# Cross attention scores in groups of 32 rows, self attention one head at a time, in an eight-core decoder kernel

## Chip, cores and metric

The kernel runs on the eight cores of one Trainium2 chip. Each core computes one of the eight sequences by itself; nothing is exchanged between cores. The metric is the device time in microseconds of the slowest core.

## What is computed

A two-layer pre-norm decoder on x of 256 x 128 per core, with a context of 64 x 128. Cut to what matters here (`ln` is the layer norm without gains):

```python
x = x + mixer(ln(x))                       # state space mixer, "m"
x = x + cross(ln(x), ctx)                  # L0_xattn, "x0": 16 heads of 8, 64 keys, biases on q, k, v, o
x = x + ffn_moe(ln(x))                     # L0_ffn: self attention "s0" (16 heads of 4, 256 keys), then 8 experts, top 2
x = x + gqa(ln(x))                         # L1_attn, "s1": rms norm, 16 query heads of 8, 4 kv heads, 256 keys
x = x + cross_rope(ln(x), ctx)             # L1_xattn, "x1": 16 query heads, 4 kv heads, 64 keys, rotary
x = x + gelu_mlp(ln(x))                    # L1_ffn, "f"

# each attention:
scores = einsum('bhqd,bhkd->bhqk', q, k) * scale
attn = softmax(scores, axis=-1)
ctx = einsum('bhqk,bhkd->bhqd', attn, v)
```

## The kernel before

Every tensor of a core stays on chip after one load. The queries make two tiles (T = 2) of 128 rows. Each engine has one program, written by hand in order; semaphores (`PerLayer` counters) join them. The order of the program is therefore the order of the work on each engine, and an instruction that waits holds everything behind it on that engine.

**Cross attention** (`cross(L)` on each engine, layers x0 and x1). TensorE (`pe`) transposes x, projects the queries, and makes scores twice: once by query in bf16 (L1235, four matmuls 128 x 512) for the row maxima, which VectorE (`dve`) takes (L915, one reduction of 128 x 1024 per tile), and once by key in f32 (`scores`, L1240). For the latter the keys stand in `kall`, 128 rows x 16 heads x 64 keys, where each head's block is zero outside of its own 8 rows; a matmul takes two heads, all 128 rows and 128 queries, 16 of them a layer. The negated maxima are transposed (L1245, with `identb`, the identity in bf16), copied to `negmaxT` and added into the same PSUM by matmuls with a 0/1 pattern `headsel` (`less_maxima`, L1250). ScalarE (`act`) takes four exponentials of 128 x 512 (L619). `sums` (L1261) multiplies the probabilities with the pattern `denpat` to get denominators, spread over each head's rows; `values` (L1272) multiplies with `vx`. VectorE takes two reciprocals of 128 x 128 (L921), two products (L926), and `projected` (L1279) follows.

**Self attention** (`attention(L)`, s0 and s1). Each of q and k is split in three bf16 parts, which stand in rows: W = 32 rows a head in s0 (four heads in 128 rows), W = 64 in s1 (two heads). The keys `kz` are padded with zeros to 128 rows, one 256-column block a head (`key_block`, L976 and L633 copy them from PSUM; the zeros come from POOL, L520). `scores_by_query` (L1357) makes 512 columns (two heads) a matmul, VectorE reduces them to maxima (L986 two heads, L992 four heads at a time) into `qs`, `pair_with_maxima` and `with_maxima` (L1367, L1377) transpose the queries again with their maxima in an extra row, a copy makes `QM`, `scores_by_key` (L1395) gives the shifted scores, ScalarE the exponentials (L687, 16 of 128 x 512 a layer), `values` (L1408) the outputs with the denominator in an extra column. `values` writes 32 output partitions per matmul, four heads beside each other, in f32. A trailing part transposes (L1417), normalises (L1013 to L1016), transposes back (L1485), copies (L712), and projects (L1492 or L1547).

POOL (`pool`, GpSimd) does the root of the variance (L443), constants, zeroing (L475) and `kall` (`context_keys`, L471). `keep_busy(n)` (L1100) issues matmuls on ones that nobody reads. The last feed-forward layer is L1552 to L1564 on TensorE.

Of the kernel before, what the change touches and what calls it, by code (L numbers as in the profile page):

```python
# [16 lines left out]
H = 16  # L17
# [19 lines left out]


# [10 lines left out]
MID_COLS = [("wc", 128), ("wout", 128), ("headmask", H), ("denpat", 64), ("x0bk", 1),  # L49
# [29 lines left out]
def decoder(nc, x_in, ctx_in, params_in, early_in, mid_in, late_in, later_in, rows_in, later_rows_in, w1_in, w2_in, b2_in, fw1_in, fw2_in, out):  # L79
    with ExitStack() as stack:  # L80
# [74 lines left out]
        headsel = sb("headsel", [16, H, C], BF16)  # L155
# [4 lines left out]
        vx = {L: sb(f"vx_{L}", [128, 4, 64]) for L in ("x0", "x1")}  # L160
# [20 lines left out]
        kz = {L: sb(f"kz_{L}", [128, SELF[L]["kv"], S], BF16) for L in SELF}  # L181
# [35 lines left out]
        headsel_ready, vx_blank = sem("headsel_ready"), sem("vx_blank")  # L217
# [45 lines left out]
        a_filled = PerLayer("a_filled", ATT, counts(T, 5 * T))  # L263
        max_ready = PerLayer("max_ready", ATT, counts(T, 5 * T))
        maxT_filled = PerLayer("maxT_filled", ATT, counts(T, 5))
        maxT_ready = PerLayer("maxT_ready", ATT, counts(T, 5))
# [3 lines left out]
        o_ready = PerLayer("o_ready", CR, T)  # L270
# [10 lines left out]
        kz_ready = PerLayer("kz_ready", SE, 2)  # L281
        by_row_ready = PerLayer("by_row_ready", SE, {"s0": 9, "s1": 6})
# [5 lines left out]
        den_filled = PerLayer("den_filled", CR, T)  # L288
# [41 lines left out]
        def key_block(L, a, half):  # L330

            W, HB, KG = SELF[L]["W"], SELF[L]["HB"], SELF[L]["KG"]
            groups = slice(KG // 2 * half, KG // 2 * half + KG // 2)
            view = kz[L][W * a:W * a + W, :, :].rearrange("p (g a) s -> p g a s", a=HB)
            src = bankb(SELF_K[L])[W * a:W * a + W, 0:KG * S].rearrange("p (g s) -> p g s", s=S)
            return view[:, groups, a, :], src[:, groups, :]
# [5 lines left out]
        def queries_with_maxima(L, q, pair=None):  # L342

            n = SELF[L]["QG"] // 4
            if pair is not None:
                of = pair_rows(L, pair)
                return QM[L][of, pair if n == 2 else 0, :], bankb(pair_bank(L, pair))[of, 0:S]
            return QM[L][:, n * q:n * q + n, :].rearrange("p g s -> p (g s)"), bankb(SELF_M)[:, 0:n * S]
# [5 lines left out]
        def pair_rows(L, pair):  # L354

            return slice(64 * pair, 64 * pair + 64) if SELF[L]["HB"] == QH else slice(0, 128)

        def pair_bank(L, pair):

            return SELF_M if SELF[L]["HB"] == QH else (SELF_M, SELF_Q[2])[pair]  # L360

        def score_step(q, u):


            n = 4 * q + u
            kc, pair = (u % 2, u // 2) if q == 0 else (u // 2, u % 2)
            return kc, pair, SELF_S[n % 2] if n < LATE_S else (2, 3, *SELF_S)[(n - LATE_S) % 4]

        def maxima_done(q, t):

            return T * (q + 1) + t + 1

        def cross_values(L, a):

            v = vx[L][64 * a:64 * a + 64, :, 8 * a:8 * a + 8]
            return bass.AP(v.tensor, v.offset, [v.ap[0], [16 + 32, 2], [64, 4], [1, 8]])
# [10 lines left out]
        MAXB, DENB, OB = (0, 2), (0, 2), (1, 3)  # L387
        BUSY = 2
        LATE_S = 10
        SELF_K, SELF_Q = {"s0": 6, "s1": 4}, (3, 5, 6)  # L390
        SELF_S, SELF_M = (4, 5), 7
        SELF_O, SELF_OQ, SELF_OT = (6, 0), (1, 2, 3), (7, 4)
# [26 lines left out]
        def _(pool):  # L419
# [73 lines left out]
            pool.memset(own_states(0, 1), 1.0).then_inc(mixer_blank, 1)  # L493
            mixer_deviation()
# [15 lines left out]
            normalised_residual("m", "bout")  # L510
            context_keys("x0")
            for L in CR:
                pool.memset(vx[L][:, :, :], 0.0).then_inc(vx_blank, 1)

# [41 lines left out]
        def _(act):  # L556
# [42 lines left out]
            def cross(L):  # L599
                transposed(L, xT)  # L600
                if L == "x0":
                    act.wait_ge(weights_summed, 3)
                    act.copy(wself[:, :], bank(0)[:, 0:384]).then_inc(weights_centred, 1)
                    act.activation(mlab[:, :], bank(0)[:, 448:449], ACT.Identity, bias=col("mlab")).then_inc(weights_centred, 1)
                    act.copy(wcross[:, 128:384], bank(1)[:, 0:256]).then_inc(weights_centred, 1)
# [6 lines left out]
                def maxima(t):  # L612
                    act.wait_ge(maxT_filled.sem, maxT_filled.at(L, t + 1))
                    act.copy(negmaxT[:, 128 * t:128 * t + 128], bankb(MAXB[t])[0:16, 0:128]).then_inc(maxT_ready.sem, 1)

                def probabilities(t, half):
                    n = 2 * t + half
                    act.wait_ge(s_filled.sem, s_filled.at(L, n + 1))
                    act.activation(cross_p(n), bank(4 + n), ACT.Exp, scale=CROSS_SCALE).then_inc(p_ready.sem, 1)  # L619

                maxima(0)
# [10 lines left out]
            def keys_by_row(L, a, half):  # L632
                act.copy(*key_block(L, a, half)).then_inc(by_row_ready.sem, 1)  # L633
# [1045 lines left out]
```

## Time and profile before

| | us |
|---|---|
| median of 3 runs | 129.82 (128.87 to 130.53) |
| the profiled execution | 131.24 |
| its slowest core (7), first to last instruction | 129.4 |
| its other seven cores | 125.2 to 127.0 |
| outside of the span (131.24 - 129.4) | 1.84 |

| stage, slowest core | from | to |
|---|---|---|
| mixer | 0 | 19.4 |
| cross x0 | 19.4 | 40.0 |
| self s0 | 40.0 | 65.3 |
| experts | 65.3 | 81.3 |
| self s1 | 81.3 | 105.4 |
| cross x1 | 105.4 | 120.1 |
| last feed-forward | 120.1 | 129.4 |

The page counts TensorE busy for 111.5 us (86%), VectorE for 72.5 (56%), ScalarE for 63.9 (49%), POOL for 35.3 (27%). A matmul's record is longer than what it adds to a stream of matmuls, since they overlap in the array; what one adds is read from start to start. An f32 matmul leaves two records, a transpose one.

### The profile page before, as it was taken

What the parts mean: (1) busy time and instruction counts of PE and PEld (TensorE: products, weight loads), DVE (VectorE), ACT (ScalarE), POOL (GpSimd) and SP (SyncE); (2) the same over time, 40 slices, a digit from 0 to 9 for tenths busy, and PEclk for the clock granted to TensorE, in tenths of its full rate; (3) what the DMA queues carried; (4) which work ended last, traced back from release to release, by engine and by line L of the source; (5) the groups of instructions that cost most, each with busy time, mean ns of one, the idle gap of its engine ahead of it and who ended that gap; (6) DMA issues with size and microseconds to landing.
All of it is one profiled execution on the core that took longest, in us unless ns stands there. A gap on an engine that the chain in (4) does not pass through costs nothing.

```text
span 129.4 us, 2347 instructions; the slowest of 8 cores (125.2 to 129.4 us)
## 1 busy us (share of the span) xinstructions
PE 111.5 (86%) x883; PEld 73.2 (57%) x883; DVE 72.5 (56%) x205; ACT 63.9 (49%) x153; POOL 35.3 (27%) x64
## 2 busy tenths in 40 slices
PE   5799849779997677999999999767999979998892
PEld 2266734458785322345689998533345357786392
DVE  0745846970055988772454735769992444607601
ACT  4035331404111599779557377187979322246080
POOL 5653666991002960000045500300000013000400
PEclk9999996797569999999999999999999999999999
DMA  4899992000000000000000000000000000000001
GB/s 114 168 287 316 340 327 103 0 0 0 0 5 0 3 3 0 0 0 5 0 0 0 0 5 0 0 3 0 5 0 0 0 5 0 0 0 5 0 0 41
DMA packets 2587, 5.61 MB, mean 43 GB/s; under 512 B 656, under 2 KB 1296, under 8 KB 2320
## 3 DMA queue, kind: packets, MB, share of 16 engines
q1 hardware_dynamic: 2432, 5.45, 14.2%
q8 instruction: 7, 0.11, 0.4%
q14 instruction: 4, 0.03, 0.1%
q10 hardware_dynamic: 144, 0.01, 0.1%
HBM read 5.33 MB, written 0.13 MB: 42 GB/s over the span
## 4 chain that ended last, share of the span: by engine, by line
PE 47%; DVE 19%; issue 15%; ACT 7%; POOL 6%; DMA 4%; POOLq 1%; SPq 0%; DVEq 0%; ACTq 0%
PE psum L1408 7%; PE psum L1395 6%; PE psum L1507 5%; PE psum L1519 5%; DVE identb L912 5%; PE psum L1240 4%; DMA early<-weights_early 4%; PE psum L1357 3%; ACT kz_s L633 3%; DVE qs_s L986 2%; POOL rstd L443 2%; PE psum L1557 2%; POOL kall_x L471 1%; PE psum L1564 1%; PE psum L1261 1%
## 5 line engine op out<-in xcount | busy, mean ns | idle before, releaser
L443 POOL TENSOR_TENSOR rstd<-veps,minus_half 128x2 f32<-128x2 f32 x5 | 3.5, 708 | 57.8 <-DVE veps L775 57.8
L687 ACT ACTIVATE P<-psum 128x512 f32<-128x512 f32 x32 | 17.6, 603 | 3.4 <-PE psum L1395 3.0
L1100 PE MATMUL psum<-busy 128*128 128x512 bf16 (+1 forms) x52 | 14.6, 392 | 1.3 <-POOL busy L477 1.3
L992 DVE TENSOR_REDUCE qs_s<-psum 128x4 bf16<-128x1024 f32 x12 | 14.4, 1226 | 1.0 <-PE psum L1357 1.0
L1240 PE MATMUL psum<-qT,kall_x 128*128 128x128 f32 x64 | 11.7, 325 | 0.0
L1357 PE MATMUL psum<-kz_s,QA_s 128*128 128x512 bf16 x32 | 9.9, 381 | 2.0 <-ACT kz_s L633 0.8
L1395 PE MATMUL psum<-QM_s,kz_s 128*128 128x256 bf16 (+1 forms) x64 | 10.7, 274 | 0.8 <-ACT QM_s L692 0.4
L921 DVE RECIPROCAL rden<-psum 128x128 f32<-128x128 f32 x4 | 3.7, 942 | 13.4 <-PE psum L1261 13.4
L1240 PEld LDWEIGHTS psum<-qT,kall_x 128*128 128x128 f32 x64 | 9.5, 220 | 1.4 <-ACT qT L610 0.2
L1408 PE MATMUL psum<-P,vp_s 128*32 128x256 f32 x128 | 9.4, 388 | 0.0
L1100 PEld LDWEIGHTS psum<-busy 128*128 128x128 bf16 x52 | 5.5, 116 | 6.5 <-issue 3.2
L1395 PEld LDWEIGHTS psum<-QM_s,kz_s 128*128 128x128 bf16 (+1 forms) x64 | 4.9, 97 | 7.4 <-DVE QM_s L979 1.6
L725 ACT ACTIVATE hid<-psum,later 128x256 f32<-128x256 f32 x16 | 6.7, 471 | 4.4 <-PE psum L1507 4.4
L546 POOL TENSOR_TENSOR lexp<-euler,lg 128x16 f32<-128x16 f32 x1 | 3.0, 3027 | 19.2 <-DVE lg L1029 19.2
L1519 PE MATMUL psum<-w,hid 128*128 128x128 f32 x64 | 8.3, 276 | 0.0
L1519 PEld LDWEIGHTS psum<-w,hid 128*128 128x128 f32 x64 | 8.0, 192 | 0.3
L1507 PE MATMUL psum<-mlaT,w 128*128 128x256 f32 x32 | 8.0, 382 | 0.0
L619 ACT ACTIVATE P<-psum 128x512 f32<-128x512 f32 x8 | 4.7, 593 | 6.0 <-PE psum L1250 6.0
L1065 DVE SCALAR_TENSOR_TENSOR x<-psum,gate,x 128x128 f32<-128x128 f32 x14 | 4.3, 346 | 4.2 <-PE psum L1519 3.9
L912 DVE CAST identb<-early 128x128 bf16<-128x128 f32 x1 | 6.3, 6252 | 0.0
L1507 PEld LDWEIGHTS psum<-mlaT,w 128*128 128x128 f32 x32 | 5.6, 191 | 0.5
L986 DVE TENSOR_REDUCE qs_s<-psum 128x2 bf16<-128x512 f32 x8 | 5.0, 691 | 1.1 <-PE psum L1357 1.1
(265 smaller groups left out, 212.9 us busy)
## 6 DMA issues: line engine op xcount, KB each, us to landing
w<-expert_w SPq DMA_DIRECT2D x2, 1024.0 KB, 12.3
fw<-mlp_w SPq DMA_DIRECT2D x2, 256.0 KB, 13.1
later<-weights_later SPq DMA_DIRECT2D x1, 487.0 KB, 10.3
later_rows<-bias_rows_later SPq DMA_DIRECT2D x1, 456.0 KB, 8.4
mid<-weights_mid SPq DMA_DIRECT2D x1, 424.5 KB, 6.5
late<-weights_late SPq DMA_DIRECT2D x1, 385.5 KB, 7.2
early<-weights_early SPq DMA_DIRECT2D x1, 370.0 KB, 4.8
rows<-bias_rows SPq DMA_DIRECT2D x1, 256.0 KB, 6.7
```

What stands on the lines that cost most here:

```text
L687: act.activation(P[:, h:h + 2, kc, :], bank(at).rearrange("p (h s) -> p h s", h=2), ACT.Exp, scale=A["scale"]).then_inc(p_ready.sem, 1)
L725: act.activation(hid[:, n, :], bank(e % 4)[:, f * S:f * S + S], ACT.Gelu, bias=col("b1")[:, n:n + 1]).then_inc(hid_ready, 1)
L912: dve.tensor_copy(identb[:, :], col("ident")).then_inc(identb_ready, 1)
L986: dve.tensor_reduce(qs[L][:, h:h + 2, 0], bank(2 * t + pair).rearrange("p (h c) -> p h c", c=S), AX.X, ALU.max, negate=True).then_inc(max_ ...
L992: dve.tensor_reduce(qs[L][:, h:h + QH, 0], psum[:, 2 * t:2 * t + 2, :].rearrange("p b (h c) -> p (b h) c", c=S), AX.X, ALU.max, negate=Tru ...
L1100: pe.matmul(bank(to)[:, 0:width], busy[:, 0:128], busy[:, 0:width], start=True, stop=True)
L1240: pe.matmul(bank(4 + 2 * t + g // 4)[:, g % 4 * 128:g % 4 * 128 + 128], flat(kall[L])[:, g * 128:g * 128 + 128], qT[:, t * 128:t * 128 + 1 ...
L1357: ins = pe.matmul(bank(2 * t + pair), QA[L][:, h // HB, t * 128:t * 128 + 128], kz[L][:, h % kv:h % kv + 2, :].rearrange("p h s -> p (h s) ...
L1395: ins = pe.matmul(bank(at)[:, i * S:i * S + S], kz[L][of, h % kv, kc * 128:kc * 128 + 128], QM[L][of, h // HB, :], start=True, stop=True)
L1408: ins = pe.matmul(bank(SELF_O[u])[32 * c:32 * c + 32, 0:S], vp[L][:, lo:lo + 32], P[:, QH * q + c, kc, :], start=(half == 0 and kc == 0), ...
L1507: ins = pe.matmul(bank(e % 4)[:, f * S:f * S + S], w1[:, n * 128:n * 128 + 128], mlaT[:, :], start=True, stop=True)
L1519: ins = pe.matmul(to, hid[:, n, t * 128:t * 128 + 128], w2[:, n * D:n * D + D], start=(f == 0), stop=(f == F - 1))
```

## The change

In words, part by part.

1. **Cross, scores.** `scores(g)` uses only the 32 rows in which its two heads live, and all 256 queries in one matmul: 8 matmuls a layer instead of 16, in four row groups that write four different banks. `headsel` becomes 128 x 2 x 128 with patterns in each row group, made by four POOL `is_equal` operations ahead of `context_keys("x0")`; `negmax` is spread to 128 columns, so its transpose and `negmaxT` have 128 rows; `less_maxima` stays at 16 matmuls a layer, now of 32 rows. An exponential reads 2 x 256 columns of two banks. The copy of the second tile's maxima goes from ScalarE to VectorE.
2. **Cross, denominators.** `sums`, `denpat` and the 128 x 128 reciprocals go. `vx` has 32 columns per pair of heads with a one beside each head's values. The output then has features and denominators in rows; for each tile it is copied (VectorE, 128 x 256), transposed to queries (two transposes), divided (a reciprocal of 128 x 16 and a product), transposed back, copied (ScalarE), projected. Between them stand `keep_busy` of 2 to 4.
3. **Self, keys.** `kz` and its zeroing go; `KA` holds the keys without padding: one copy of 128 x 512 on VectorE, and in s0 one more on ScalarE.
4. **Self, one head per unit.** `scores_by_query(h)` and `scores_by_key(h)` are two matmuls of 256 columns each on the head's own 32 or 64 rows, and rotate over three banks each; VectorE takes 16 reductions of 128 x 512 instead of four such and six of 128 x 1024; the maxima are transposed in six `GRANULES` of 2, 2, 4, 4, 2, 2 heads. The order on TensorE is rewritten. The last `values` are issued two heads at a time.
5. **Moved.** The `x1q` weights (L1212) and their copy (L605) go from x0 to the end of s0. The zeroing of `vx` goes from behind `context_keys` to POOL's start. The Gelu table is loaded inside of `cross("x1")`, behind the exponentials.

```diff
+GRANULES = ((0, 2), (2, 4), (4, 8), (8, 12), (12, 14), (14, 16))
...
             pool.memset(own_states(0, 1), 1.0).then_inc(mixer_blank, 1)
+            for L in CR:
+                mark(pool.memset(vx[L][:, :, :], 0.0))
+            pool.memset(negmax[:, :, :, :], 0.0).then_inc(negmax_blank, 1)
...
             normalised_residual("m", "bout")
+            for i in range(2):
+                for a in range(2):
+                    pool.tensor_scalar(headsel[:, i, 64 * a:64 * a + 64], col("headrow").broadcast_to([128, C]), float(2 * i + a), None,
+                                       ALU.is_equal).then_inc(headsel_ready, 1)
             context_keys("x0")
-            for L in CR:
-                pool.memset(vx[L][:, :, :], 0.0).then_inc(vx_blank, 1)
...
-            pool.tensor_copy(headsel[:, :, :], col("ident")[0:16, 0:16].unsqueeze(2).broadcast_to([16, H, C])).then_inc(headsel_ready, 1)
-            for L in SE:
-                blank(flat(kz[L]).bitcast(F32))
...
                 for t in range(T):
+                    dve.wait_ge(o_filled.sem, o_filled.at(L, t + 1))
+                    dve.tensor_copy(oX[:, t, :], bank(OB[t])[:, 0:S]).then_inc(ox_ready.sem, 1)
+                    dve.wait_ge(ox_by_query.sem, ox_by_query.at(L, t + 1))
+                    mark(dve.reciprocal(rcross[:, t, :], by_head_of(t)[:, :, DEN]))
+                    settle()
+                    dve.tensor_tensor(onX[:, t, :].rearrange("p (h d) -> p h d", d=8), by_head_of(t)[:, :, 0:8],
+                                      rcross[:, t, :].unsqueeze(2).broadcast_to([128, H, 8]), ALU.mult).then_inc(onX_ready.sem, 1)
...
-                def scores(t, g):
-                    pe.matmul(bank(4 + 2 * t + g // 4)[:, g % 4 * 128:g % 4 * 128 + 128], flat(kall[L])[:, g * 128:g * 128 + 128],
-                              qT[:, t * 128:t * 128 + 128], start=(g % 4 == 0), stop=False, skip_group_check=True)
+                def scores(g):
+                    j, i = g // 2, g % 2
+                    of = slice(32 * j, 32 * j + 32)
+                    to = bank(4 + j).rearrange("p (t i q) -> p t i q", t=T, i=2)[:, :, i, :]
+                    pe.matmul(to, flat(kall[L])[of, g * 128:g * 128 + 128], qT[of, :], start=(i == 0), stop=False, skip_group_check=True)
...
+                for i in range(2):
+                    for j in range(4):
+                        scores(2 * j + i)
+                transposed_maxima(0)
+                keep_busy(2, OB[0])
...
                 less_maxima(0, 0)
                 less_maxima(0, 1)
+                keep_busy(4, OB[0])
+                transposed_maxima(1)
...
                 less_maxima(1, 0)
+                values(0, 0)
                 less_maxima(1, 1)
                 values(0, 1)
+                keep_busy(4, OB[1])
+                by_query(0)
                 values(1, 0)
                 values(1, 1)
+                by_feature(0)
+                keep_busy(2, 7)
                 projected(0)
+                by_query(1)
+                keep_busy(4, 7)
+                by_feature(1)
+                keep_busy(2, 7)
                 projected(1)
...
+                def scores_by_query(h):
+                    of = head_rows(L, h)
+                    if h >= 3:
+                        pe.wait_ge(max_ready.sem, max_ready.at(L, h - 2))
                     for t in range(T):
+                        ins = pe.matmul(bank(SELF_A[h % 3])[:, t * S:t * S + S], QA[L][of, h // HB, t * 128:t * 128 + 128],
+                                        KA[L][of, h % kv // HB, :], start=True, stop=True)
+                    ins.then_inc(a_filled.sem, 1)
...
+                def scores_by_key(h):
+                    of = head_rows(L, h)
...
+                    if h >= 3:
+                        pe.wait_ge(p_ready.sem, p_ready.at(L, h - 2))
+                    for kc in range(2):
+                        ins = pe.matmul(bank(SELF_S[h % 3])[:, kc * S:kc * S + S], KA[L][of, h % kv // HB, kc * 128:kc * 128 + 128],
+                                        QM[L][of, h // HB, :], start=True, stop=True)
...
+                with_maxima(1)
+                scores_by_query(6)
+                copied(3)
+                scores_by_key(2)
+                scores_by_query(7)
+                scores_by_key(3)
...
+                scores_by_query(15)
+                scores_by_key(10)
+                with_maxima(4)
                 values(1, 1)
+                scores_by_key(11)
+                scores_by_key(12)
+                with_maxima(5)
+                scores_by_key(13)
                 values(2, 0)
+                scores_by_key(14)
+                scores_by_key(15)
                 values(2, 1)
...
+                values(3, 0, (0, 1))
+                values(3, 1, (0, 1))
+                values(3, 0, (2, 3))
+                values(3, 1, (2, 3))
+                if L == "s0":
+                    lo = LATE_AT["x1q"][0]
+                    pe.matmul(bank(QB)[:, 0:256], centre[:, :], late[:, lo:lo + 256], start=True, stop=True).then_inc(weights_summed, 1)
```

## Rows read from the trace of the kernel before

**Rows 1.** All cores: span, mean granted TensorE clock (1 is 2.4 GHz).
```profile
core 4: 127.0 us, clock 0.987
core 7: 129.4 us, clock 0.960
```

**Rows 2.** Core 7, windows: length, busy PE PEld DVE ACT POOL, PEclk, DMA.
```profile
30.00:37.70 7.70, 7.70 (x72) 6.39 (x75) 0.96 (x1) 2.02 (x5) 0.00 (x0) 0.56 0.01 2
...
45.90:62.30 16.40, 14.67 (x127) 5.98 (x127) 10.98 (x15) 14.75 (x28) 1.37 (x3) 1.00 0.01 1
87.00:102.40 15.40, 14.40 (x135) 6.48 (x133) 11.17 (x15) 12.16 (x24) 0.00 (x0) 1.00 0.01 1
110.00:119.50 9.50, 9.10 (x120) 7.27 (x120) 4.21 (x6) 4.27 (x8) 0.00 (x0) 1.00 0.01 2
...
122.50:129.00 6.50, 4.39 (x34) 3.93 (x34) 0.83 (x3) 2.69 (x10) 0.00 (x0) 1.00 0.07 20
```

**Rows 3.** Core 7, chain that ended last, in s1: start, length, what.
```profile
93.13 0.57 PE psum L1408 x8
94.46 0.22 PE psum L1395 x2
...
99.00 0.98 PE psum L1395 x8
99.98 1.00 PE psum L1408 x16
```

**Rows 4.** Core 7, timeline of mixer, x0, s0's start: start, busy, engine, line, shapes, idle.
```profile
6.27 0.60 POOL L497 TENSOR_SCALAR dskip_diag<-early,params 128x128 f32<-128x128 f32 x1
...
17.90 1.05 ACT L593 CAST kallb_x<-kall_x 128x1024 bf16<-128x1024 f32 x1 [2.68 <-POOL kall_x L471]
...
21.93 6.25 DVE L912 CAST identb<-early 128x128 bf16<-128x128 f32 x1
...
23.09 1.14 PE L1212 MATMUL psum<-late,centre 128*128 128x256 f32 x2
...
28.26 0.22 PE L1245 MATMUL psum<-identb,negmax 128*16 128x128 bf16 x1 [0.87 <-DVE negmax L915]
...
50.54 0.60 ACT L687 ACTIVATE P<-psum 128x512 f32<-128x512 f32 x1
```

**Rows 5.** Core 7, timeline of x1.
```profile
109.98 1.05 PE L1240 MATMUL psum<-qT,kall_x 128*128 128x128 f32 x8
...
112.25 0.60 ACT L619 ACTIVATE P<-psum 128x512 f32<-128x512 f32 x1 [0.71 <-PE psum L1250]
...
116.39 0.60 ACT L619 ACTIVATE P<-psum 128x512 f32<-128x512 f32 x1 [0.82 <-PE psum L1250]
...
119.56 0.49 DVE L791 TENSOR_TENSOR x<-psum,base 128x128 f32<-128x128 f32 x2 [0.46 <-PE psum L1279]
```

**Rows 6.** Core 0, timeline of PE: the mixer's matmuls in four row groups.
```profile
11.32 0.50 PE L1149 MATMUL psum<-driven,inject 32*128 32x128 f32 x8 [0.23 <-DVE lag_own L866]
```

**Rows 7.** Core 7, 45 to 62.4 us, groups by form: busy, mean ns, idle before.
```profile
L992 DVE TENSOR_REDUCE qs_s<-psum 128x4 bf16<-128x1024 f32 x6 | 7.3, 1227 | 1.0 <-PE psum L1357 1.0
...
L633 ACT COPY kz_s<-psum 32x512 bf16<-32x512 bf16 x6 | 3.5, 576 | 0.1
L986 DVE TENSOR_REDUCE qs_s<-psum 128x2 bf16<-128x512 f32 x4 | 2.5, 691 | 0.5 <-PE psum L1357 0.5
```

**Rows 8.** Core 7, timeline of the end of s1.
```profile
102.76 0.52 PE L1417 MATMUL psum<-early,oT 128*128 128x128 f32 x2
...
103.67 0.50 PE L1485 MATMUL psum<-early,on_s 128*128 128x128 f32 x2 [0.17 <-DVE on_s L1016]
...
104.04 0.44 ACT L712 COPY onT<-psum 128x128 f32<-128x128 f32 x2 [2.62 <-PE psum L1485]
104.45 0.68 PE L1547 MATMUL psum<-s1out,onT 128*128 128x128 f32 x4 [0.16 <-ACT onT L712]
105.01 0.49 DVE L791 TENSOR_TENSOR x<-psum,base 128x128 f32<-128x128 f32 x2 [1.22 <-PE psum L1547]
```

More of the change, by code:

```diff
@@ L338, in cross_p, with head_rows, granule @@
+        def head_rows(L, h):
+            W = SELF[L]["W"]
+            a = h % SELF[L]["HB"]
+            return slice(W * a, W * a + W)
         def cross_p(n):
             return P[:, n, :, :].rearrange("p a b -> p (a b)")
[L342 to L348, printed above, removed]
+        def granule(L, k):
+            lo, hi = GRANULES[k]
+            W, HB = SELF[L]["W"], SELF[L]["HB"]
+            each = min(HB, hi - lo)
+            first = W * (lo % HB)
+            return lo // HB, (hi - lo) // each, each, slice(first, first + W * each)
@@ L707, in attention @@
+                probabilities(3)
+                maxima(2)
+                for h in range(4, H):
+                    probabilities(h)
                 if L == "s0":
                     act.activation(table_carrier[:, :], zero[:, :], ACT.Gelu).then_inc(act_step, 1)
+                    act.wait_ge(weights_summed, 3)
+                    act.copy(wcross[:, 128:384], bank(QB)[:, 0:256]).then_inc(weights_centred, 1)
                 for t in range(T):
@@ L1210, in cross @@
                               skip_group_check=True).then_inc(weights_summed, 1)
-                    lo = LATE_AT["x1q"][0]
-                    pe.matmul(bank(1)[:, 0:256], centre[:, :], late[:, lo:lo + 256], start=True, stop=True).then_inc(weights_summed, 1)
                 if L == "x1":
@@ L1266, in values @@
+                    for i in range(2):
+                        for j in (2 * half, 2 * half + 1):
+                            of = slice(32 * j, 32 * j + 32)
+                            ins = pe.matmul(bank(4 + j)[:, t * S + i * 128:t * S + i * 128 + 128], headsel[of, i, :], negmaxT[of, t * 128:t * 128 + 128],
+                                            start=False, stop=True, skip_group_check=True)
+                    ins.then_inc(s_filled.sem, 1)
                 def values(t, half):
@@ L1286, in cross @@
-                maxima(0)
-                scores(0, 4)
-                scores(0, 5)
+                for i in range(2):
+                    for j in range(4):
+                        scores(2 * j + i)
+                transposed_maxima(0)
+                keep_busy(2, OB[0])
+                if L == "x0":
+                    pe.wait_ge(headsel_ready, 4)
+                pe.wait_ge(maxT_ready.sem, maxT_ready.at(L, 1))
                 less_maxima(0, 0)
-                scores(0, 6)
-                scores(0, 7)
@@ L1590 @@
                 lag[p, r, r - (R - 1 - phase[p])] = D
-    cross_rows = lambda w: w.reshape(2, 4, 2, 8, D).transpose(1, 0, 2, 3, 4).reshape(128, D)
     headmask = np.repeat(np.eye(H, dtype=f32), 8, axis=0)
-    denpat = np.zeros((2, C, 2, 2, 2, 8), f32)
-    for a in range(2):
-        for r in range(2):
-            denpat[a, :, r, r, a] = 1.0
     def self_rows(w, d):
```

420 lines of the change are left out of this document (170 added, 250 removed).

## Prediction

> **What bounds the kernel now.** I looked at the spans of all cores first [rows 1]. Core 7 has 129.4 us at a mean clock of 0.960, core 4 has 127.0 at 0.987. So the slowest core is slow by its clock, not by its work. The windows say where [rows 2]: from 30.0 to 37.7 core 7 ran at a mean of 0.56 of full clock, in the middle of x0. I count the 2.4 us between the two cores as the price of that fall.
>
> Second, the chain that ended last. From 91 to 102 us in s1 it hardly leaves TensorE [rows 3], and s0's later part looks the same. The windows agree [rows 2]: PE is busy for 14.4 of 15.4 us in s1's main part, VectorE 11.2, ScalarE 12.2. So both self attentions are bound by TensorE once they are running, and ScalarE and VectorE have some 3 us of room. In s0 the start is another matter: ScalarE copies padded key blocks, six of 0.58 us [rows 7], and TensorE waits for them.
>
> Third, the timelines of the crosses. In x1 PE is busy for 9.1 of 9.5 us [rows 2]; the first exponential starts at 112.25 and the fourth at 116.39 [rows 5], though one takes 0.60: between them TensorE makes scores. In x0 one thing more: the cast of `identb` takes 6.25 us, from 21.93 to 28.18, while POOL zeroes buffers, and the transpose of the maxima starts at 28.26, right behind it [rows 4].
>
> **The change part by part.** All times are on a core whose clock did not fall in x0's body, such as core 4; the clock comes last.
>
> *Scores of the crosses.* Eight records (four f32 matmuls of 128 columns) on all 128 rows take 1.05 us [rows 5]; the mixer's four on 32 rows each, in four row groups, take 0.50 for the same eight records [rows 6]. One record's tail of some 0.2 is in both, so four row groups add about 0.3 where four full ones add 0.85. The new scores are two such sets with twice the columns. Without any overlap they take what the old ones took, 32 records of 128 columns at 0.106 or 3.4 us, since half as many matmuls are twice as long; with the overlap of [rows 6] two times 0.6. These are the bounds, and I take 1.2, as [rows 6] is the same form.
>
> *x1.* The first exponential needs the first tile's maxima, a transpose and a copy, which are as late as before: 112.25 again. The other three then follow at 0.60, as no scores stand between: the fourth starts at 114.05 instead of 116.39, 2.3 us earlier. The tail gets longer. The steps, from starts at the end of s1, where the same kinds of steps stand [rows 8]: transpose to queries, divide, transpose back 0.91 (102.76 to 103.67), to the copy 0.37, to the projection 0.41, to the sum 0.56; in all 2.25 a tile, and ahead of it a copy of 128 x 256 of about 0.45 (the two of them at the end of s1 take 0.3 each for half the width). The second tile's first transpose is queued on TensorE behind the first tile's projection. Tile 0: values done about 114.1, copied 114.55, projection starts at 116.25. Tile 1: transpose at about 116.65, sum at 118.9, done 119.15 to 119.4. Before it was done at 119.56 + 0.49 = 120.05 [rows 5]. **x1: -0.7**, bounds -0.3 to -1.2 (the second if the tail's latencies are those of single instructions and not of pairs). The Gelu table (1.3 us) fits between the last exponential and the first copy of the tail, at 114.7 to 116.1; if it were late, the copy would be, by a few tenths.
>
> *x0.* As x1, and three things more. L1212 (1.14 us of PE [rows 4], about half at full clock) and its copy on ScalarE leave the path to the queries: -0.65. The `identb` cast: POOL zeroes 2.3 us less and has no `headsel` left at that place (1.1 us), so the cast ends some 3 us earlier and the maxima wait for the reductions alone; together with the 0.65 they are there about 1.6 us earlier. Against it: four POOL operations now stand ahead of `kall`. A POOL operation on 128 x 128 takes 0.60 [rows 4], so four of half the width take between 1.2 and 2.4 with a fixed part; I take 1.4. `kall` feeds the cast of `kallb`, 1.05 us of ScalarE [rows 4], and ScalarE's copy of x transposed is queued behind it. The zeroing of `vx` (0.56) no longer delays the sum of the mixer, so x is ready 1.2 us earlier, but that copy cannot start before about 20.4, against 19.9: +0.4, which is in the 1.6. From the first exponential on the stage is x1's: -0.7. **x0: -2.2**, bounds -1.2 to -3.0.
>
> *Self, s0 and s1.* What TensorE issues in one layer, by start to start [rows 3]: two matmuls of 256 columns 0.22, so 32 by query and 32 by key 6.9, as before (the padding cost no columns). `values` of four heads 0.50 when repeated (1.00 for two), 0.57 when it comes from scores, and eight score matmuls behind it take 0.98 instead of four times 0.22: a change of the tile shape costs 0.07 on the way in and 0.10 on the way out. In all a layer adds up to some 12.9 us before (6.9, eight `values` with five excursions 4.9, transposes 1.1); of 16.4 and 15.4 us [rows 2] TensorE then idles 3.5 in s0 and 2.5 in s1, at the start. Before there are five excursions, now the transposes of the maxima are excursions too (128 rows, where the scores have 32 or 64): 6 x 0.17 = +1.0. The last four heads' values go as four calls of two heads; each is at most a full f32 matmul of 256 columns, 0.43 (twice two records of 0.106 [rows 5]), at least half of 0.50: 1.0 to 1.7 instead of 1.0; I take +0.7. Waits of the finer units: 0.3. Added: 2.0 a layer.
>
> Taken off: neighbouring heads stand in different row groups and different banks, so their matmuls can run beside each other. [rows 6] shows a factor near 2.5 for single matmuls in four groups; here two in a row share a group, and only every second one meets another group. I take 1.5 in s0 (four groups): 6.9 to 4.6, -2.3; and 1.3 in s1 (two groups): -1.6. Bounds are no overlap at all, 0, and the full factor, -4.1 and -2.5 (where VectorE becomes the bound, see below).
>
> The start: in s0 the six key copies go and one stays, so the first exponential starts at about 48.8 instead of 50.54 [rows 4]; idle time of PE at the start shrinks from 3.5 to 2.1 us, -1.4. In s1 it goes from 2.5 to 2.1, -0.4. VectorE has 16 reductions of about 0.60 from start to start (0.69 each alone [rows 7]), 9.6 us, against four of 0.6 and six of 1.17, 9.4: no change, and it would allow s1's end 0.7 earlier than now, s0's 2.2 earlier, and no more. **s0: +2.0 - 2.3 - 1.4 = -1.7** (bounds +0.6 and -2.2). **s1: +2.0 - 1.6 - 0.4 = 0** (bounds +1.6 and -0.7). The moved weights matmul at s0's end takes the place of a `keep_busy`, while VectorE copies: nothing, or 0.1.
>
> Here the Trainium skill speaks against the change (TensorEngine Tiling, Key Properties: a change of the tiling mode drains the array). By that rule the 6 extra excursions are never free; the trace agrees, with 0.17 each. The same skill (TensorE: Matmul & The Clock Gate, Part 3) gives 3.07 times for four row tiles of K = 32 and 512 columns; with that figure as an estimate the scores of s0 would take 2.2 instead of 4.6.
>
> *Clock.* Core 7 paid for its fall in x0 (0.56 over 7.7 us [rows 2]) about 2.4 us against core 4 [rows 1]. Ahead of it TensorE had waited for the `identb` cast and then issued a few matmuls with pauses. After the change TensorE has less to do in a cross: in x1's 9.5 us its busy time of 9.1 [rows 2] shrinks by about 2.2 of scores and 1.7 of sums, so by some 40%, filled a little by `keep_busy`. A fall there is more likely on one of eight cores, but each costs less, as less is left to slow down: about 1.0 in a cross, and more if it lasts into what follows. I allow 2.0 for the slowest core.
>
> **The sum.** Undisturbed: -2.2 - 1.7 + 0 - 0.7 = -4.6. The profiled execution, 131.24, is a span of 129.4 and 1.84 outside of it. Its span less the fall is 127.0; 127.0 - 4.6 + 2.0 = 124.4, and with the 1.84 **126.2 us**. The median of the runs, 129.82, lies 1.4 under this execution and 1.0 above an undisturbed one (127.0 + 1.84 = 128.8), so runs before hold part of such a fall; after it I expect the allowance in the median run, and 126.2 stands for the median.
>
> **Rivals.**
> 1. *Row groups don't overlap* (the change does not do what it says). For it: the matmuls come in pairs on the same rows, and each unit has its own wait; [rows 6] is a case without either. The scores stay at 6.9 and s0 costs +0.6 and s1 +1.6; cross scores overlap still, as they are like [rows 6]. 128.8 - 2.9 + 2.2 + 2.0 = 130.1.
> 2. *The clock falls in x1's tail* and stays low through `keep_busy(44)` and the last feed-forward. This is the one that ends slower. For it: x1's tail is now a row of small steps with pauses from 114 to 119. Against it: the granted clock stayed at 1.00 there [rows 2]. Price: `keep_busy(44)`, 11 x 0.215 = 2.4 us, takes twice that and its end passes the arrival of xn by about 2.2; the feed-forward's matmuls, 4.0 of 4.39 busy [rows 2], add up to 4.0. 126.2 - 1.0 (part of the allowance) + 6.2 = 131.4, and 132.4 with a fall in x0 on the same core too. From a cost of 3.6 over the forecast on it makes the kernel slower than before.
> 3. *Full overlap*, at the factor of [rows 6]. TensorE stops being the bound in s0 and s1, VectorE's reductions are: -2.2 and -0.7, and few falls, as 1.0: 128.8 - 2.9 - 2.9 + 1.0 = 124.0.
>
> **How the numbers follow.** Forecast 0.50 (124.5 to 128.5), rival 1 0.18, rival 2 0.14, rival 3 0.18. A measurement of this kernel tells about 2% from no change, so faster means below 127.2 and slower above 132.4. Of the forecast's half, 0.36 lies below 127.2 and 0.14 above; rival 3 is faster; rival 1 is mostly the same, 0.05 slower; rival 2 gives 0.06 same and 0.08 slower. Faster 0.54, same 0.33, slower 0.13. The range takes rival 3's lower side and rivals 1 and 2 up to 131: 122.8 to 130.9.
>
> **What would show it.** Right: the four exponentials of x1 within 2.5 us; the `identb` cast under 3 us; s0's first exponential near 3 us after its first key copy; score matmuls by query of one head starting before the former head's are through. Wrong: score matmuls 0.108 apart everywhere (rival 1); PEclk under 1 after 112 us on the slowest core (rival 2); the copy of x transposed in x0 later than 21 us, if the four POOL operations are dearer than 0.6 each; a chain of waits in s0 that runs over ScalarE or VectorE.

## The result and the profile after

The changed kernel takes 138.02 us (median of 4 runs, 136.63 to 141.26), beside 130.1 us for the kernel before on the same chip: a ratio of 1.059, 95% interval 1.046 to 1.072. It is **slower**, and outside the predicted range of 122.8 to 130.9. Ratios here and below compare only fast runs of two kernels, those in which neither half of the chip was over 1% longer at a lower clock and the time was within 1.5% of the kernel's fastest; medians are over all runs. The profiled execution took 141.26, a span of 139.5 and 1.76 outside of it; it is the slowest of the four, 3.2 us above the median, so what its cores lost is more than the usual.

All cores again, as in [rows 1]; now the mean clock is low on every one:

```profile
core 0: 135.3 us, clock 0.836
...
core 5: 139.5 us, clock 0.816
core 6: 126.0 us, clock 0.919
```

The page of core 5: the clock over the span in 40 slices, then the groups of the self attentions.

```profile
PEclk9999995555686855555799999999655899999999
...
L975 DVE TENSOR_REDUCE qs_s<-psum 128x2 bf16<-128x512 f32 x32 | 20.6, 689 | 7.0 <-PE psum L1338 6.9
L674 ACT ACTIVATE P<-psum 128x512 f32<-128x512 f32 x32 | 17.6, 597 | 12.9 <-PE psum L1363 12.8
...
L1376 PE MATMUL psum<-P,vp_s 128*32 128x256 f32 x128 | 15.4, 573 | 0.1
L1338 PE MATMUL psum<-KA_s,QA_s 32*128 32x256 bf16 (+1 forms) x64 | 13.4, 350 | 1.6 <-DVE qs_s L975 1.3
L1363 PE MATMUL psum<-QM_s,KA_s 32*128 32x256 bf16 (+1 forms) x64 | 11.0, 369 | 1.8 <-ACT QM_s L678 1.6
```

The 5s are stretches at 1.2 GHz: x0 and s0 first, s1 later. VectorE and ScalarE idle for TensorE's scores. The windows of core 5 answer to [rows 2]: x0, the body of s0, the body of s1, then x1's tail and the feed-forward.

```profile
20.00:38.00 18.00, 15.54 (x95) 7.47 (x95) 7.13 (x12) 5.43 (x14) 5.78 (x15) 0.53 0.11 40
...
52.00:66.00 14.00, 13.53 (x103) 3.47 (x102) 6.92 (x14) 8.51 (x16) 0.00 (x0) 0.50 0.00 1
...
95.00:112.00 17.00, 15.08 (x124) 5.35 (x124) 10.01 (x19) 10.71 (x21) 0.00 (x0) 0.70 0.00 1
116.00:130.00 14.00, 11.70 (x111) 6.92 (x112) 7.19 (x24) 5.76 (x14) 1.40 (x2) 1.00 0.00 1
```

TensorE is busy for 13.53 of 14.00 us and yet has 1.2 GHz all that time; [rows 2] had 1.00 in the same body at 14.67 of 16.4 us. (Each record is longer at half the clock, so the two shares are not to be compared as work; but the engine was not idle.) In s1 the granted clock was 0.50 for 6.9 to 10.3 us, by core (on core 5 from 98.8 to 109.0 us), and came back within the body. The columns are those of [rows 2] in every such fence. The chain of waits in s0 shows what 1.2 GHz costs; in [rows 3] two score matmuls take 0.22 and the values of four heads (x8) 0.57:

```profile
53.13 0.54 PE psum L1338 x2
53.66 1.01 PE psum L1376 x8
...
55.23 1.01 PE psum L1376 x8
```

On a core that kept its clock the crosses did what was forecast. Core 6, timeline of x0 and x1 (beside [rows 4, 5]):

```profile
19.24 0.37 ACT L602 COPY xT<-psum 128x256 f32<-128x256 f32 x1
...
20.94 2.69 DVE L899 CAST identb<-early 128x128 bf16<-128x128 f32 x1
...
23.26 1.15 PE L1226 MATMUL psum<-qT,kall_x 32*128 32x256 f32 x16
...
109.44 2.24 ACT L619 ACTIVATE P<-psum 128x512 f32<-128x512 f32 x4 [0.38 <-PE psum L1238]
```

To compare kernels core by core I cut each span at the ends of VectorE's sums that write `x` (the instruction of the last row of [rows 5]): m to x0, x0 to the first sum behind the router (s0), from there through the experts to s1's sum (s1), s1 to x1. Least to most over the eight cores, us:

| kernel | x0 | s0 | s1 | x1 |
|---|---|---|---|---|
| before | 17.7 to 20.7 | 31.3 to 32.7 | 34.0 | 14.55 |
| after | 15.7 to 21.8 | 32.6 to 37.5 | 37.7 to 39.2 | 13.75 |
| e1 changed crosses, old self | 17.3 to 21.8 | 31.3 to 32.9 | 34.0 to 35.5 | 13.75 |
| e2 old crosses, changed self | 16.5 to 18.9 | 35.5 to 36.6 | 37.0 to 40.2 | 14.55 |
| e3 before, few rows | 17.7 to 17.8 | 36.1 to 37.0 | 42.0 to 44.5 | 14.55 |
| e4 after, all rows | 15.7 to 21.8 | 31.8 to 34.2 | 36.3 to 37.4 | 13.75 |
| e5 after, full matmuls between | 15.7 to 21.8 | 51.2 to 53.3 | 42.7 to 54.5 | 13.75 |
| e6 after, x0's pause filled | 15.4 to 15.8 | 32.3 to 36.7 | 37.7 to 39.3 | 14.53 |
| e10 changed crosses, two repairs | 15.6 to 16.8 | 31.3 to 34.3 | 34.0 | 13.75 |

Cores 4 to 7 of e1, e2, e3 and e4 had a granted clock of 0.81 for 5 to 9 us in the experts (e1's core 5: 0.81 from 71 to 79 us). This is in the upper figures of their s1; the readings below hold on cores 0 to 3 too, which did not have it.

After's core 5 against core 4 of before, whose clock fell only once, for 3.4 us from 20.2 on: x ready 1.6 earlier (18.3 and 19.9), x0 +3.6, s0 +6.2, s1 +5.2, x1 -0.8, the rest -0.1: +12.5, which is 139.5 - 127.0.

### The profile page after: what moved, and what is told of

Its sections match the earlier page's. It is cut to its first block, busy times and chain, and to the rows that moved or that the text cites. A ratio compares the mean times of both kernels' runs of the same rounds, so it can differ in the third digit from the quotient of the medians.

```text
span 139.5 us, 2305 instructions; the slowest of 8 cores (126.0 to 139.5 us)
## 1 busy us (share of the span) xinstructions
PE 117.9 (85%) x846; PEld 65.5 (47%) x846; DVE 72.9 (52%) x223; ACT 61.0 (44%) x149; POOL 33.6 (24%) x70
## 4 chain that ended last, share of the span: by engine, by line
PE 55%; issue 13%; DVE 13%; ACT 7%; POOL 5%; DMA 4%; POOLq 1%; SPq 0%; DVEq 0%; ACTq 0%
PE psum L1376 10%; PE psum L1492 5%; PE psum L1363 5%; PE psum L1504 5%; PE psum L1338 5%; DMA early<-weights_early 4%; DVE qs_s L975 3%; PE psum L1352 2%; ACT P L674 2%; PE psum L1247 2%; PE psum L1542 1%; PE psum L1226 1%; POOL kall_x L469 1%; PE psum L1218 1%; PE psum L1085 1%
## 5 line engine op out<-in xcount | busy, mean ns | idle before, releaser
L975 DVE TENSOR_REDUCE qs_s<-psum 128x2 bf16<-128x512 f32 x32 | 20.6, 689 | 7.0 <-PE psum L1338 6.9
L1085 PE MATMUL psum<-busy 128*128 128x512 bf16 (+1 forms) x65 | 19.5, 402 | 1.3 <-POOL busy L475 1.3
L1376 PE MATMUL psum<-P,vp_s 128*32 128x256 f32 x128 | 15.4, 573 | 0.1
L1338 PE MATMUL psum<-KA_s,QA_s 32*128 32x256 bf16 (+1 forms) x64 | 13.4, 350 | 1.6 <-DVE qs_s L975 1.3
L1363 PE MATMUL psum<-QM_s,KA_s 32*128 32x256 bf16 (+1 forms) x64 | 11.0, 369 | 1.8 <-ACT QM_s L678 1.6
L1338 PEld LDWEIGHTS psum<-KA_s,QA_s 32*128 32x128 bf16 (+1 forms) x64 | 4.2, 104 | 7.3 <-DVE qs_s L975 4.7
L1363 PEld LDWEIGHTS psum<-QM_s,KA_s 32*128 32x128 bf16 (+1 forms) x64 | 3.1, 105 | 9.1 <-issue 3.0
L1376 PEld LDWEIGHTS psum<-P,vp_s 128*32 128x32 f32 x128 | 3.6, 134 | 5.4 <-issue 4.0
L903 DVE TENSOR_REDUCE negmax<-psum 128x16 bf16<-128x1024 f32 x4 | 4.7, 1220 | 2.5 <-PE psum L1218 2.5
L1352 PE MATMUL psum<-identb,qs_s 128*128 128x128 bf16 (+1 forms) x28 | 4.9, 290 | 0.9 <-DVE qs_s L975 0.9
```

Source lines behind the costliest of these rows:

```text
L903: dve.tensor_reduce(negmax[:, t, :, 0:4], psum[:, 2 * t:2 * t + 2, :].rearrange("p b (h c) -> p (b h) c", c=C), AX.X, ALU.max, negate=True ...
L975: dve.tensor_reduce(qs[L][:, h:h + H + 1:H, 0], bank(SELF_A[h % 3]).rearrange("p (t c) -> p t c", c=S), AX.X, ALU.max, negate=True).then_i ...
L1085: pe.matmul(bank(to)[:, 0:width], busy[:, 0:128], busy[:, 0:width], start=True, stop=True)
L1338: ins = pe.matmul(bank(SELF_A[h % 3])[:, t * S:t * S + S], QA[L][of, h // HB, t * 128:t * 128 + 128], KA[L][of, h % kv // HB, :], start=Tr ...
L1352: ins = pe.transpose(bankb(SELF_M)[of, g * S + t * 128:g * S + t * 128 + 128], qs[L][:, h:h + each, :], identb[:, :])
L1363: ins = pe.matmul(bank(SELF_S[h % 3])[:, kc * S:kc * S + S], KA[L][of, h % kv // HB, kc * 128:kc * 128 + 128], QM[L][of, h // HB, :], star ...
```

## The experiments

Theory A: the self attentions' score matmuls on 32 or 64 rows do not hold the clock. Theory B: their one-head units with more waits lose it. Theory C: the lighter crosses start the falls.

**e1, changed crosses alone**, and **e2, changed self attentions alone**: each takes one half of the diff.

> The changed cross attentions (and the x1 query weights summed in s0) with the self attentions of the kernel before. Where the self attentions lose the clock (theory A: by their score matmuls on 32 or 64 rows; theory B: by their one-head units, each with waits of its own): no stretch at the 1.2 GHz level later than 30 us, and the gains of both crosses are kept, x0 1.8 us (17.7 to 15.9 from x add to x add) and x1 0.8 us, so about 127.5 us, ratio 0.98. Theory C, the crosses' lighter TensorE work starts the falls: stretches of 7 us or more at 1.2 GHz in s0 and s1 as in the changed kernel, and 134 to 139 us.

> The crosses of the kernel before with the changed self attentions. Theories A and B: 1.2 GHz stretches of 7 to 20 us in s0 and of 7 to 10 us in s1 as in the changed kernel, and 2.6 us more than it (the crosses' gain is missing), about 140.5 us, ratio 1.08. Theory C: full clock through s0 and s1 and 128 to 131 us.

e1: 131.81 us, ratio 0.981 (0.970 to 0.993). This ratio rests on two of e1's twelve runs; the medians over all runs are level, 131.81 and 131.88. s0 and s1 are back to within 1.6 us, x1 keeps its 0.8, but x0 gains less than it could: the clock falls between 18 and 22 us, comes back by 28 us on six cores (three of these fall once more for 3.4 us at 35 to 38) and only at 42 us on cores 4 and 6. e2: 138.92 us, ratio 1.062 (1.046 to 1.078), clock 0.828 to 0.886. So the loss is in the self attentions, and C is out as the main cause; it has a part of its own in x0.

**e3, before with few rows.** Nothing but the rows of the score matmuls is changed. It leaves out the second head of each pair, whose scores come out as zero:

```diff
-  QA[L][:, h // HB, ...],  kz[L][:, h % kv:h % kv + 2, :]
+  QA[L][of, h // HB, ...], kz[L][of, h % kv:h % kv + 2, :]     # of = the rows of the pair's first head
-  of = pair_rows(L, pair) if q == 0 else slice(0, 128)         # scores_by_key
+  of = slice(W * ((h - i) % HB), W * ((h - i) % HB) + W)
```

> The kernel before with one thing changed: each score matmul of the self attentions reads only the rows of its first head (32 in s0, 64 in s1) in place of 128; units, banks, copies, waits and column counts stay (the second head of a pair then gets scores of zero, so the output is not the reference's). Theory A (few rows do not hold the clock): stretches of 5 us or more at 1.2 GHz in the bodies of s0 and s1 on most cores and 133 to 139 us. Theory B (units and waits): granted clock as before, 1.0 from 52 us on, and 129 to 131 us, ratio 0.99 to 1.01.

**e4, after with all rows**, the reverse: `of = slice(0, 128)` in `scores_by_query`, the granule's written rows in `scores_by_key` (64 for s0's granules of two heads). Scores are then sums over several heads, and the scale in the exponential is a thousandth of the right one; both change numbers, not the work.

> The changed kernel with one thing changed: the score matmuls of the self attentions read all 128 rows (64 where only these are written at that point: the granules of two heads in s0) in place of the 32 or 64 of one head; units, banks, copies and waits stay. A head's scores are then sums over several heads, with the exponent's scale a thousandth to keep them finite, so the output is not the reference's. Theory A: no stretch at 1.2 GHz in the bodies of s0 and s1, and 127 to 132 us. Theory B: stretches of 7 us or more stay, and 136 to 141 us.

e3: 145.2 us, 10% over the 131.88 of before beside it and more than the 133 to 139 expected; all eight cores fall in both bodies. e4: 134.9 us, ratio 1.022 (1.011 to 1.033), where the changed kernel had 1.059; theory A had said 127 to 132, so the clock came back and the time only in part. Windows of e3, core 5 (start of s0, body of s0, body of s1):

```profile
37.60:44.00 6.40, 4.61 (x34) 2.51 (x33) 4.74 (x19) 3.43 (x12) 5.08 (x7) 1.00 0.01 1
44.00:64.00 20.00, 18.67 (x110) 5.49 (x114) 10.86 (x15) 14.51 (x27) 0.76 (x2) 0.50 0.00 1
...
92.00:112.00 20.00, 19.43 (x102) 7.12 (x106) 10.59 (x13) 11.36 (x22) 0.00 (x0) 0.58 0.00 1
```

Windows of e4, core 0 (s0, s1):

```profile
35.00:52.00 17.00, 13.71 (x114) 7.22 (x115) 13.84 (x34) 10.28 (x26) 5.85 (x8) 1.00 0.01 1
...
82.00:103.00 21.00, 17.52 (x175) 10.10 (x174) 13.66 (x31) 12.36 (x26) 0.00 (x0) 1.00 0.00 1
```

In e3 TensorE is busy for 18.67 of 20 us at 1.2 GHz, with the units, waits and columns of before. In e4 it has pauses, 3.3 us of 17, and stays at 2.4. That decides for A against B. (The body of e4's s1 is at full clock on every core; in s0 cores 2 and 4, which came out of x0 with a fallen clock, fell once more for 3.4 us. What e4 still has over before lies in x0, up to 21.8 us, and in the units.) e4 also prices the one-head units by themselves: on cores at full clock s0 takes 31.8 against 31.3, s1 36.3 against 34.0. Part of the 2.3 is one wait, for ScalarE's copy of queries with maxima. Timeline of TensorE, e4, core 0, s1:

```profile
85.29 0.61 PE L1363 MATMUL psum<-QM_s,KA_s 128*128 128x256 bf16 x4 [0.24 <-ACT QM_s L678]
...
87.70 0.38 PE L1363 MATMUL psum<-QM_s,KA_s 128*128 128x256 bf16 x2 [1.25 <-ACT QM_s L678]
```

And the same in the changed kernel, core 6, s1 (the first row just before a fall, the others behind it, at full clock again):

```profile
86.09 0.27 PE L1363 MATMUL psum<-QM_s,KA_s 64*128 64x256 bf16 x1 [1.26 <-ACT QM_s L678]
...
93.46 0.39 PE L1363 MATMUL psum<-QM_s,KA_s 64*128 64x256 bf16 x4
...
94.36 0.28 PE L1338 MATMUL psum<-KA_s,QA_s 64*128 64x256 bf16 x1
94.36 0.28 PE L1363 MATMUL psum<-QM_s,KA_s 64*128 64x256 bf16 x1
```

Row groups do overlap: four matmuls in 0.39 instead of 0.61, and two that start at the same 94.36. Rival 1 is wrong, at least for s1's two groups; s0's four groups were never seen at full clock over a stretch.

**e5, full matmuls between.** One matmul of 128 rows and 256 columns ahead of each unit's scores:

```diff
+  pe.matmul(bank(SELF_A[h % 3])[:, 0:S], busy[:, 0:128], busy[:, 0:S], start=True, stop=True)   # scores_by_query
+  pe.matmul(bank(SELF_S[h % 3])[:, 0:S], busy[:, 0:128], busy[:, 0:S], start=True, stop=True)   # scores_by_key
```

> The changed kernel with one more matmul of 128 rows and 256 columns ahead of each unit's score matmuls in the self attentions (32 a layer, into the bank that the unit then overwrites; the output stays). At full clock one takes some 0.2 us in the records, so 3 to 6 us more TensorE work a layer. Theory A (the score matmuls on few rows let the clock fall): the clock stays at 2.4 GHz in the bodies of s0 and s1, s0 (x add to x add) 32 to 34 us and s1 36 to 38 us on all cores in place of up to 37.5 and 39.2, and about 134 us in all although work was added. Theory B (units and waits): the stretches at 1.2 GHz stay, and with the work added 141 to 146 us.

Far off both: 171.48 us, ratio 1.304, against some 134 by theory A and 141 to 146 by B. Windows of core 1, s0 and s1, then its TensorE in s1:

```profile
44.00:75.00 31.00, 31.00 (x145) 8.79 (x144) 11.77 (x20) 10.49 (x19) 0.00 (x0) 0.56 0.00 1
95.00:122.00 27.00, 24.35 (x183) 11.69 (x181) 16.58 (x43) 13.98 (x32) 1.28 (x2) 1.00 0.00 1
```

```profile
106.73 0.28 PE L1363 MATMUL psum<-busy 128*128 128x256 bf16 x1
106.95 0.39 PE L1365 MATMUL psum<-QM_s,KA_s 64*128 64x256 bf16 x2
107.27 0.28 PE L1363 MATMUL psum<-busy 128*128 128x256 bf16 x1
107.48 0.39 PE L1365 MATMUL psum<-QM_s,KA_s 64*128 64x256 bf16 x2
```

In s1 (64 rows) four cores held the clock and four did not; in s0 (32 rows) none did, although TensorE was busy without a gap. By its own terms e5 speaks against A, since the stretches at 1.2 GHz stayed, and it does not single out B, whose units and waits s0 and s1 share. What holds A up is e3 and e4; what e5 refutes is A's further claim that full matmuls between the narrow ones would save the clock. One full matmul before every two narrow ones was not enough in s0. The starts also show the price at full clock: 0.54 from filler to filler, 0.22 for the filler and 0.32 for two matmuls that take 0.22 in a row of their own kind, so 0.10 for a change of the tile shape, as the prediction had it.

**e6, the changed kernel with x0's pause filled**: `keep_busy(28)` for `keep_busy(4)` behind the transposes of x in the crosses.

> The changed kernel with keep_busy(28) in place of keep_busy(4) behind the transposes of x in both crosses, so that TensorE has full-array work in the 2.2 us in which x0 waits for the xT copy. Theory A with a part of its own for x0 (TensorE's idle stretch at 17 to 20 us starts x0's fall, which the changed crosses' few-row matmuls then prolong on some cores): x0 (x add to x add) 16 us or less on all cores in place of 15.7 to 21.8; the falls in s0 and s1 stay, as nothing is changed there; about 134 us. Theory C (everything starts in the crosses): with x0's fall gone, those of s0 and s1 are gone too, and about 126 us.

135.59 us, ratio 1.034 (1.029 to 1.039). The row of TensorE's first projection in x0, with the idle time before it: first the changed kernel, then e6, both core 6.

```profile
19.66 0.71 PE L1187 MATMUL psum<-wcross,xT 128*128 128x128 f32 x4 [2.49 <-ACT xT L602]
19.66 0.71 PE L1187 MATMUL psum<-wcross,xT 128*128 128x128 f32 x4 [0.98 <-ACT xT L602]
```

Window of e6's core 3, x0 and the start of s0:

```profile
18.00:38.00 20.00, 15.09 (x138) 8.22 (x135) 12.16 (x32) 8.03 (x25) 10.29 (x22) 1.00 0.21 67
```

x0 takes 15.4 to 15.8 on all cores, at full clock until about where s0's scores start; s0 and s1 still fall. So in x0 it is an idle TensorE that starts the fall, and the falls of s0 and s1 do not need it: theory C would have had them go. x1 lost its 0.8: there the filler is on the path.

**e7 and e8, the same on e1** (e7), or instead of the filler the xT copy ahead of the cast of `kall` (e8).

> The changed crosses with the self attentions of before and keep_busy(28) in place of keep_busy(4) behind the transposes of x in both crosses. If x0's idle stretch of TensorE starts its fall: x0 16 us or less on all cores, s0 31.4, s1 34.0, x1 13.8 us, which makes 124 to 126 us, ratio 0.95 to 0.965. If it does not: x0 stays at 17.3 to 21.8 us on most cores, 127 to 130 us, ratio 0.98.

> The changed crosses with the self attentions of before, and in x0 ScalarE copies xT before it casts kall (1.04 us), not after. xT then lies 1 to 1.5 us earlier, TensorE's idle stretch ahead of x0's projection shrinks from 2.2 us to about 1 us, and kall's cast still ends before the 128x512 products of the maxima need it. If the idle stretch starts the fall: x0 15 us or less on most cores, 123 to 126 us, ratio 0.95 to 0.965. If it does not, only the copy's 1 us: 126 to 129 us, ratio 0.975.

Both missed: ratios 1.011 (1.005 to 1.017) and 1.009 (1.003 to 1.014), x0 17.0 to 19.3 and 18.9 to 20.0; in e7 the filler cost x1 its 0.8 too. The clock now held to 26 to 30 us and fell there on six cores of e7, and at 25 to 28 us on all of e8. Timeline of e7, core 7, one of the two that did not fall in x0:

```profile
20.84 2.27 POOL L483 MEMSET kz_s<- 128x2048 f32 x2
...
21.99 4.90 DVE L929 CAST identb<-early 128x128 bf16<-128x128 f32 x1
...
26.16 0.66 POOL L483 MEMSET vp_s<- 128x672 f32 x1
...
26.97 0.23 PE L1267 MATMUL psum<-identb,negmax 128*128 128x128 bf16 x1 [1.51 <-DVE negmax L933]
```

The transpose waits for `identb`, whose cast ends with GpSimd's long blanks, at 26.89 (the trace puts the wait down to the maxima). The old self attentions need `kz` blanked, and that brings the wait back which the change had removed. The cast takes 4.90 us here and 2.69 where `kz` is not blanked meanwhile. The Trainium skill says that VectorE in its two-port modes and GpSimd contend for one port pair, and that the one who comes first has it for its whole instruction (SBUF — State Buffer, Who interferes with whom). The trace agrees in that the cast ends 0.07 us behind the end of a blank (26.16 + 0.66 = 26.82); that it is held up through a whole row of blanks, and not one, is what this trace shows, and whether the cast runs in such a mode no run shows.

**e9 to e12.** `kz` blanked after the other blanks (e9); also `keep_busy(28)` in x0 alone (e10); also e8's order (e11); both repairs on the kernel before (e12).

```diff
             settle()
+            for L in SE:
+                blank(flat(kz[L]).bitcast(F32))
+            settle()
             pool.memset(gate[:, :, :], 0.0).then_inc(blanks, 1)
```

> The changed crosses with the self attentions of before, but GpSimd blanks kz after the other blanks, in its idle time, and not ahead of them. Theory D (VectorE's cast of identb ends only with the end of GpSimd's blanks, 4.90 us with kz's two among them and 2.69 us without): the cast ends within 3 us, the first negated maxima are transposed 2 us earlier, x0 (x add to x add) 16 to 18 us on most cores, 126 us, ratio 0.97. Against it (the cast is as long, or kz's blanks later hold up the same work): x0 as with the blanks ahead, 17.3 to 21.8 us, ratio 0.98 to 1.01.

> As the one before, and keep_busy(28) in place of keep_busy(4) behind x0's transposes of x alone (not x1's, where it cost 0.8 us). If both causes of x0's clock fall are then gone (TensorE idle at 17 to 20 us, and idle again while the cast holds up the transposes): clock 1.0 in all of x0, x0 15.8 us on all cores, s0 31.4, s1 34.0, x1 13.75, 123 to 125 us, ratio 0.945 to 0.96: faster than both kernels. If the falls go on from another cause: x0 17 to 20 us, ratio 0.99 to 1.01.

> As the one before with ScalarE's copy of xT ahead of the cast of kall in x0 and keep_busy(20). If the copy's place is on the path once the cast of identb is not: another 0.5 to 1 us less, x0 15 us. If the cast of identb still ends last: the same time as the one before within 0.3 us.

> The kernel before with the two repairs alone: kz's blanks after the others, and keep_busy(28) behind x0's transposes. It tells how much of the gain needs the changed crosses: x0 16.5 to 17.7 us on all cores (its core 7 had 20.7), x1 14.55; 126 to 128 us, ratio 0.97 to 0.985. If these repairs were worth nothing to before, 129 to 131 us.

e9: 132.0 us (129.2 to 133.2) beside 130.98 for before, without an interval; the cast is back at 2.2 to 2.9, x0 16.7 to 19.3, the pause at 18 us still costs clock. **e10: 126.22 us, ratio 0.973 (0.959 to 0.987), below both kernels**, though the interval reaches past a gain of 2% on its weak side and the time is short of the 123 to 125 expected. x0 takes 15.6 to 15.8 on seven cores; three cores still fall, once or twice, for 3.4 us each, from 30 us on. Timeline and, in the second fence, windows (x0, s0, s1, x1) of its core 3, which had no fall:

```profile
22.30 2.69 DVE L930 CAST identb<-early 128x128 bf16<-128x128 f32 x1
25.40 1.80 POOL L483 MEMSET kz_s<- 128x2048 f32 x1
```

```profile
18.00:34.00 16.00, 12.30 (x111) 6.48 (x112) 9.30 (x22) 5.65 (x15) 9.70 (x18) 1.00 0.26 92
34.00:65.00 31.00, 27.34 (x212) 15.96 (x213) 19.78 (x55) 22.83 (x52) 8.87 (x9) 1.00 0.01 1
65.00:99.00 34.00, 30.53 (x250) 19.44 (x248) 22.43 (x63) 21.63 (x48) 3.18 (x3) 1.00 0.01 1
99.00:113.00 14.00, 11.79 (x112) 7.00 (x113) 7.20 (x24) 5.76 (x14) 1.40 (x2) 1.00 0.00 1
```

e11: 127.87 us, no gain: x0 is 15.1 at best, but the cast takes 3.83 and four cores fall for 13.6 to 17.1 us again. e12: 129.03 us, ratio 0.998 (0.993 to 1.002), where 0.97 to 0.985 was expected: these repairs alone bring nothing.

That does not yet show that the lighter crosses are what is needed. Timeline of e12's core 0: TensorE's pause stands ahead of x's transposes, where it waits for the mixer's sum, and the filler comes behind them.

```profile
19.96 0.67 PE L1110 MATMUL psum<-early,x 128*128 128x128 f32 x2 [1.88 <-DVE x L792]
20.43 3.19 PE L1101 MATMUL psum<-busy 128*128 128x512 bf16 x7
```

In the kernel before and in e12 the zeroing of `vx` holds that sum back; part 5 of the change moved it, and in e10 the same wait is 0.23. Six cores of e12 fell for 3.4 us between 18 and 25 us and took 17.5 to 17.8 for x0. The two that did not fall there took 16.1, as core 1:

```profile
18.00:34.00 16.00, 14.55 (x146) 10.40 (x145) 9.08 (x18) 4.75 (x14) 9.13 (x18) 1.00 0.16 54
```

Against 16.1, e10's 15.6 to 15.8 is only 0.3 to 0.5 less. So most of the 2.0 us that x0 gains from before to e10 comes from the clock kept and the cast repaired, not from lighter crosses. A kernel before with nothing but the zeroing of `vx` moved, beside the two repairs, was not run.

## Why the prediction was wrong

**Right.** The crosses. Scores 1.15 us (1.2 said), four exponentials in 2.24 (within 2.5), x1 -0.8 (-0.7), the cast 2.69 (under 3), the xT copy before 21 us (19.24 on core 6; 20.79 on core 5, 20.4 said). Row groups overlap, and a change of the tile shape costs 0.10. x0 came out at -2.0 on core 6, 15.7 against the 17.7 of before's core 4 (-2.2 said), but in part by luck: the prediction took core 4 as undisturbed, and its clock had fallen for 3.4 us in x0, as on every core of before, while core 6 had no fall there. e12's two cores without one took 16.1 with the old crosses (the cast repaired), so the lighter work is the smaller part of the 2.0. Rival 2 named the right agent at the wrong place: from 116 to 130 us the clock of core 5 is 1.00.

**Mis-sized.** The waits of the finer units: 0.3 a layer said, and s1 has one of 1.25 alone. Without any overlap the prediction gave s0 +0.6 and s1 +1.6; e4 measured +0.5 and +2.3. The prediction's two figures hold 1.0 for changes of the tile shape around the transposes, which e4 with its 128 rows does not make in s1, so there e4 lies 1.7 over the prediction's working. And s0's first exponential was to come 3 us after its first key copy; on core 6 the copy stands at 37.3 and the exponential at 41.55, with the clock at 1.2 GHz from 38.7 on. The fall of before's core 7 in x0, priced at 2.4, cost that stage 3.0 (20.7 against 17.7).

**The step that failed** is the clock. It read "After the change TensorE has less to do in a cross" and allowed 2.0 us for falls there, and none in s0 and s1. The overlap of the self attentions was counted as a gain alone. But the very matmuls that can overlap, on 32 or 64 rows, are those under which the clock fell, with TensorE as busy as before (e3: nothing else changed, 145.2 against 131.88 us). At half clock the layer is bound by TensorE more than it ever was: s0 +1.3 to +6.2 where -1.7 was said, s1 +3.7 to +5.2 where 0 was said. The overlap's gain at full clock is real in single rows and could not be measured for a whole layer, since no run kept the clock with few rows in s0.

In x0 the allowance was too small as well. On core 5 the clock was at 1.2 GHz from 20.3 to 37.3 us, and that took the forecast gain and 3.6 us more; on cores 1 and 4 it came back only at 43.8 and 42.3 us, behind the end of x0.

**Open.** e3 and e4 show that the rows decide; whether the number of rows or the row-group form of the matmul does it is not told apart, as here one comes with the other. Nor is it told apart what begins a fall in s0: on core 6 the clock fell at 38.7 us, 0.4 behind the first narrow score matmul (38.27), and ahead of that TensorE had paused for 1.03 us, with full clock; before has the same pause in the same place and kept its clock there (core 0 fell once, 6 us later). Why e5's fillers held s1 on four cores only is open too.

## What to carry to other kernels

Before a matmul is narrowed to a few rows for the sake of overlap, count what half a clock costs on everything around it: here zero-padded keys on 128 rows, with twice to four times the needed products, were the faster form, and narrowing alone cost 10%. Row groups paid in the crosses, where the narrow part is 1.2 us long. Take a mixed change apart: the crosses' half of this one, with its moved zeroing, is worth 2.7% (1.3 to 4.1) once two things in x0, a pause of TensorE at its start and blanks on GpSimd beside a cast, are repaired, and each of these repairs without the other gained nothing that could be measured. And look at the clock of the core that you take as undisturbed: a fall in the reference makes a gain look like less work.

## What was not expected of the hardware

- TensorE busy for 13.53 of 14.00 us (after), 18.67 of 20.00 (e3) and 31.00 of 31.00 (e5), with the granted clock at 0.50, 0.50 and 0.56: a busy engine in the records is no sign of full clock. With pauses of 3.3 us in 17 but matmuls on all rows it stayed at 1.00 (e4).
- A full matmul before every two narrow ones held the clock in no core's s0 (32 rows) and in four cores' s1 (64 rows).
- A bf16 cast of 128 x 128 on VectorE took 1.77 (e12) to 6.26 us (before) beside GpSimd's blanks, by how long these went on behind its start.
